# Seven half-size products for the own tokens' K and Q, and twelve heads kept in DRAM

**Profiler page.** How to read it: one execution, slowest core, us unless ns; L and a number is a source line. 1 busy time by engine, 2 the same in 40 slices (tenths; PEclk the granted TensorE clock), 3 DMA queues, 4 the chain that set the end, 5 groups by cost and what they waited for, 6 DMA issues and landing times.

```text
span 2151.9 us, 31696 instructions; the slowest of 8 cores (2129.4 to 2151.9 us)
## 1 busy us (share of the span) xinstructions
PE 2079.9 (97%) x11216; PEld 1082.6 (50%) x11216; DVE 1119.7 (52%) x1767; ACT 558.1 (26%) x817; POOL 206.9 (10%) x286
## 2 busy tenths in 40 slices
PE   4799999999999889899999999999999999999999
PEld 3556576675675634444444444444444444444444
DVE  4635455554554566555658566975755561121211
ACT  3543333434334232522222222222222200000000
POOL 0000000000000013011111111111111000001110
PEclk9999999999999999999999999999999999999999
DMA  8647566577567894656666676474454374455561
GB/s 200 195 72 110 105 114 110 96 123 112 101 109 131 158 170 134 167 98 125 129 129 118 128 130 125 80 155 85 79 88 89 104 195 139 77 109 126 92 143 40
DMA packets 245960, 257.61 MB, mean 120 GB/s; under 512 B 157872, under 2 KB 158128, under 8 KB 241840
## 3 DMA queue, kind: packets, MB, share of 16 engines
q0 software_dynamic: 73248, 152.06, 40.5%
q1 hardware_dynamic: 172272, 103.31, 19.8%
q10 hardware_dynamic: 288, 0.22, 0.1%
HBM read 323.44 MB, written 36.96 MB: 167 GB/s over the span
## 4 chain that ended last, share of the span: by engine, by line
PE 92%; DMA 5%; DVE 1%; ACT 1%; issue 1%; DVEq 0%; ACTq 0%; SPq 0%; POOLq 0%
PE ps L1122 35%; PE ps L1174 20%; PE ps L968 10%; PE ps L986 8%; PE ps L976 5%; PE ps L1051 3%; PE ps L1034 3%; PE ps L1004 2%; DMA arena<-arena 2%; PE ps L995 1%; PE ps L1139 1%; DMA arena<-x 1%; DMA arena<-wv 1%; PE ps L1071 1%; PE ps L962 1%; PE ps L1077 1%
## 5 line engine op out<-in xcount | busy, mean ns | idle before, releaser
L1122 PE MATMUL ps<-arena 128*128 128x512 bf16 x3472 | 759.6, 379 | 0.0
L1122 PEld LDWEIGHTS ps<-arena 128*128 128x128 bf16 x3472 | 339.7, 98 | 409.6 <-issue 0.2
L1174 PE MATMUL ps<-arena 128*128 128x512 bf16 x2032 | 438.7, 379 | 0.0
L1174 PEld LDWEIGHTS ps<-arena 128*128 128x128 bf16 x2032 | 198.8, 98 | 239.7
L1472 ACT ACTIVATE arena<-ps,arena 128x2048 bf16<-128x2048 f32 (+7 forms) x128 | 156.5, 1222 | 345.8 <-DVE arena L1246 345.8
L968 PE MATMUL ps<-arena 128*128 128x512 bf16 x1024 | 229.3, 379 | 0.0
L986 PE MATMUL ps<-arena 128*128 128x256 bf16 x1792 | 202.5, 273 | 0.0
L986 PEld LDWEIGHTS ps<-arena 128*128 128x128 bf16 x1792 | 175.3, 98 | 26.3
L1397 DVE TENSOR_TENSOR arena<-arena 128x2048 bf16<-128x2048 bf16 x48 | 56.6, 1221 | 247.7 <-PE ps L1174 247.7
L1246 DVE TENSOR_REDUCE arena<-ps 128x1 f32<-128x2048 f32 (+7 forms) x128 | 173.8, 1358 | 13.2
L968 PEld LDWEIGHTS ps<-arena 128*128 128x128 bf16 x1024 | 100.2, 98 | 116.7 <-issue 0.5
(11 more groups left out here) (81 smaller groups left out, 1559.0 us busy)
## 6 DMA issues: line engine op xcount, KB each, us to landing
arena<-w POOLq DMA_DIRECT2D x192, 512.0 KB, 7.2
arena<-x SPq DMA_DIRECT2D x15, 1024.0 KB, 13.1
arena<-wv POOLq DMA_DIRECT2D x8, 1024.0 KB, 8.7
arena<-wk POOLq DMA_DIRECT2D x8, 1024.0 KB, 8.7
arena<-wq POOLq DMA_DIRECT2D x8, 1024.0 KB, 10.5
wo_bf<-wo POOLq DMA_DIRECT2D x32, 256.0 KB, 4.3
arena<-x POOLq DMA_DIRECT2D x8, 1024.0 KB, 8.6
arena<-wo_bf POOLq DMA_DIRECT2D x16, 512.0 KB, 5.8
```

What stands on the lines that cost most here:

```text
L1122: ins = e.matmul(bank(dst), w[:, dc * 128:(dc + 1) * 128], m[:, dc, :], start=(i in (1, 5) and dc == 0), stop=(dc == 7), skip_group_check= ...
L1174: ins = e.matmul(bank(t), held[blocks[i]][:, t * 128:(t + 1) * 128], w[:, i * 512:(i + 1) * 512], start=(first and i == 0), stop=(kind == ...
```

**Timings so far.**

| | us |
|---|---|
| time, median of 3 runs | 2257.17 |
| lowest and highest | 2149.37, 2562.34 |
| profiled execution, its own time | 2153.4 |
| profiled execution, span of its slowest core | 2151.9 |
| spans of all cores in it | 2129.4 to 2151.9 |
| TensorE matmuls busy | 2079.9 (97%) |
| VectorE busy | 1119.7 (52%) |
| ScalarE busy | 558.1 (26%) |
| GpSimd busy | 206.9 (10%) |
| bytes moved by DMA | 257.61 MB, mean 120 GB/s |

**Reference program.**

```
x = L0_attn_query                                   # (4, 2048, 2048) f32
h = layernorm(x)
q, k, v = h@w_q + b_q, h@w_k + b_k, h@w_v + b_v      # 16 heads of 128
logits = q k^T / sqrt(128) - 1e10 * (1 - causal)
x = x + (softmax(logits) v) @ w_o + b_o
h = layernorm(x)
hidden = silu(h @ W1^T) * (h @ W3^T)                 # 8192 wide
hidden = fwht(hidden)                                # Walsh-Hadamard, normalised
out = x + hidden @ W2^T
```

**Modification.** The products of own tokens with the K and Q weights of pairs 1 to 7 are seen as products of 2 by 2 blocks: two halves of the model dimension (8 chunks of 128), two heads, two halves of the tokens. Instead of eight block products (8 matmuls each) there are seven (`M`), of sums and differences of the blocks, in the Winograd form. The sums of the inputs (`form_of`) are made once by GpSimd, one of them in place in `xlnT`; the sums of the weights are made for each pair, for K and for Q, by VectorE (`sum`), which also adds partial results (`U2`, `C22 of`). ScalarE copies one product out (`M5 copy`) and one from bank to bank (`M1 copy`). K of the other tokens stays as it was (4 units of 16 matmuls). V of the changed tiles uses changed weights (`v sum`). Four V tiles are done singly (`v`) in the upper half of bank 7. The memory for the sums comes out of `attnT`: heads 0 to 11 go through two places to DRAM and are loaded again at positions 104 to 109.

```diff
+PAIR_SLOTS = (
+    (("K", 0, 0),), (("K", 0, 1),), (("K", 1, 0),), (("K", 1, 1), ("M", "K", 5)),
+    (("v", 0), ("M", "K", 1)), (("v", 1), ("M", "K", 2), ("M", "K", 6)),
+    (("M", "K", 7), ("M", "K", 3)), (("M", "K", 4), ("M", "Q", 5), ("M", "Q", 1)),
+    (("v", 2), ("M", "Q", 2), ("M", "Q", 6)), (("v", 3), ("M", "Q", 7), ("M", "Q", 3)),
+    (("M", "Q", 4), ("V", 4, 5)), (("V", 6, 7),), (("V", 9, 11),), (("V", 13, 15),),
+    (("V", 8, 10),), (("V", 12, 14),))
...
     for pos in range(128):
...
+        g, p = pos // 16 + 1, pos % 16
+        kd = "K" if p < 7 else "Q"
+        if g < 8 and p in (6, 9):
+            o.add(("U2", g, kd))
         o.add(("max", pos), 2)
-        fs = [u for u in fillers(pos) if u[0] in ("V", "O14")]
-        for u in fs[:1]:
+        if g < 8 and p in (6, 9):
+            o.add(("sum", g, kd, 4))
+        fs = [u for u in fillers(pos) if u[0] in ("v", "V", "O14")]
+        if p != 10 or g == 8:
+            for u in fs[:1]:
+                o.add(u)
+            fs = fs[1:]
+        if g < 8 and p in (6, 9):
+            o.add(("C22 of", g, kd))
+        o.add(("norm", pos), 2)
+        for u in fs:
             o.add(u)
+        if g < 8:
+            for kd, i in {1: (("K", 1), ("K", 2)), 4: (("K", 3),), 6: (("Q", 1), ("Q", 2)),
+                          7: (("Q", 3),)}.get(p, ()):
+                o.add(("sum", g, kd, i))
+            if p == 13:
+                o.add(("v sum", g))
...
+        head_at = [12 + h % 2 if h < 12 else h for h in range(NH)]
+        own_t = [view(a * K, BF16, 8 * 512).rearrange("p (i c t) -> p i c t", i=4, c=8) for a in (67, 75, 83)]
+        own = [[xlnQ[:, 4 * q:4 * q + 4, 0, 8 * r:8 * r + 8, :] for q in range(2)] for r in range(2)]
+        form_of = {5: own_t[0], 6: own_t[1], 4: own_t[2], 7: own[0][1],
+                   1: own[0][0], 2: own[1][0], 3: own[1][1]}
...
             e.wait_ge(s_pe, pe[("Q", 0, 1, 1)])
             load_wq(1)
             e.wait_ge(s_pe, pe[("V0", 15)])
             load_wv(1)
             load_bo(0)
+            e.wait_ge(s_dve, dve[("ln outA", 14)])
+            e.wait_ge(s_act, act[("ln outB", 14)])
+            t1o, t2o, t4o = own_t
+            e.tensor_tensor(out=t1o, in0=own[0][1], in1=own[0][0], op=ALU.subtract).then_inc(s_form, 1)
+            e.wait_ge(s_form, 1)
+            e.tensor_tensor(out=t2o, in0=own[1][1], in1=t1o, op=ALU.subtract).then_inc(s_form, 1)
+            e.wait_ge(s_pe, pe[("Q", 0, 1, 1)])
+            e.tensor_tensor(out=own[0][1], in0=own[0][1], in1=own[1][1], op=ALU.subtract).then_inc(s_form, 1)
+            e.wait_ge(s_form, 2)
+            e.tensor_tensor(out=t4o, in0=own[1][0], in1=t2o, op=ALU.subtract).then_inc(s_form, 1)
...
+                if pos % 8 == 3 and pos > 8:
+                    spill_head(pos // 8 - 1)
...
+                if pos == 103:
+                    e.wait_ge(s_cast, 16 * 32)
+                    e.wait_ge(s_pe, pe[("M", 7, "K", 4)])
+                    load_wo(0, 0)
+                if pos == 104:
+                    load_wo(0, 1)
...
+                    load_heads(0)
+                if pos == 105:
+                    load_heads(1)
+                    e.wait_ge(s_pe, pe[("M", 7, "Q", 6)])
+                    load_heads(2)
+                if pos == 106:
+                    load_heads(3)
...
+                    load_wo(0, 2)
+                if pos == 107:
+                    load_wo(0, 3)
+                    load_heads(4)
+                if pos == 108:
+                    e.wait_ge(s_pe, pe[("v", 7, 3)])
+                    own_rows(1)
+                if pos == 109:
+                    load_heads(5)
...
+                elif kind == "M":
+                    _, g, kd, i = u
+                    b = BANK[u]
+                    if i in (5, 1):
+                        wait_out_of_bank(e, BEFORE[u])
+                    if i == 5:
+                        e.wait_ge(s_dve, dve[("sum", g, kd, 1)])
+                        e.wait_ge(s_form, 1)
+                        w = sum_a
+                    elif i == 1:
+                        e.wait_ge(s_wk if kd == "K" else s_wq, 16 * (g + 1))
+                        w = quarter(g, kd, 0, 0)
+                    elif i == 2:
+                        e.wait_ge(s_act, act[("M1 copy", g, kd)])
+                        w = quarter(g, kd, 0, 1)
+                    elif i == 6:
+                        e.wait_ge(s_act, act[("M1 copy", g, kd)])
+                        e.wait_ge(s_dve, dve[("sum", g, kd, 2)])
+                        e.wait_ge(s_form, 2)
+                        w = sum_b
+                    elif i == 7:
+                        e.wait_ge(s_dve, dve[("U2", g, kd)])
+                        e.wait_ge(s_dve, dve[("sum", g, kd, 3)])
+                        e.wait_ge(s_form, 3)
+                        w = quarter(g, kd, 1, 0)
+                    elif i == 3:
+                        e.wait_ge(s_dve, dve[("sum", g, kd, 4)])
+                        w = quarter(g, kd, 0, 1)
+                    else:
+                        e.wait_ge(s_dve, dve[("C22 of", g, kd)])
+                        e.wait_ge(s_form, 4)
+                        w = quarter(g, kd, 1, 1)
+                    for dc in range(8):
+                        ins = e.matmul(four(b), w[:, dc, :], form_of[i][:, :, dc, :],
+                                       start=(i in (1, 5) and dc == 0), stop=(dc == 7),
+                                       skip_group_check=True)
+                    ins.then_inc(s_pe, 1)
...
                     elif kind == "O14":
                         _, d, t = u
                         e.wait_ge(s_wo[d], 16 * 4)
+                        e.wait_ge(s_heads, 16 * 12)
```

More of the change, by code:

```diff
@@ L81, in fillers @@
         return [("O14", i // 4, i % 4) for i in ((7, 8) if p == 7 else () if p == 8 else (p,))]
-    first = p + sum(1 for q in TWO_UNITS if q < p)
-    return projections(g + 1)[first:first + (2 if p in TWO_UNITS else 1)]
+    return [(u[0], g + 1) + u[1:] for u in PAIR_SLOTS[p]]
 def weighted_at(pos):
@@ L236, in ring_of_units @@
             ring, r = late, 2
+        elif kind == "v":
+            bank[u] = 7
+            before[u] = last_v
+            last_v = u
+            continue
+        elif kind == "M":
+            kd, i = u[2], u[3]
+            b = {("K", 5): 5, ("K", 1): 6, ("Q", 5): 6, ("Q", 1): 5}.get((kd, i))
+            if b is not None:
+                bank[u] = b
+                before[u] = had.get(b)
+            else:
+                bank[u] = bank[u[:3] + ((1 if i in (2, 3) else 5),)]
+            if i in (3, 4):
+                had[bank[u]] = u
+            continue
         else:
@@ L462, in act_order @@
     for pos in range(128):
+        g, p = pos // 16 + 1, pos % 16
+        if g < 8:
+            if p == 4:
+                o.add(("M5 copy", g, "K"))
+            if p == 5:
+                o.add(("M1 copy", g, "K"))
+            if p == 7:
+                o.add(("C of", g, "K", 4))
+            if p == 8:
+                o.add(("M1 copy", g, "Q"))
         o.add(("exp", pos))
         for u in fillers(pos):
-            if u[0] in ("K", "Q"):
+            if u[0] == "K":
                 o.add(u)
+            elif u[0] == "M" and (u[3] in (2, 3) or u[2:] == ("Q", 4)):
+                o.add(("C of",) + u[1:])
+            elif u[0] == "M" and u[2:] == ("Q", 5):
+                o.add(("M5 copy", g, "Q"))
         for u in weighted_at(pos):
@@ L631, in build_nc @@
         s_bias = sem("bias")
+        s_form = sem("form")
+        s_att = [sem(f"att{i}") for i in range(2)]
+        s_heads = sem("heads")
         BIAS_BY_POOL = (6, 7, 4, 5)
@@ L668, in wait_bias, with quarter, dest, four @@
                 e.wait_ge(s_dve, dve[("bo", t, half)])
+        def quarter(g, kd, row, col):
+            w = wq_s if kd == "Q" else wk_1 if g == 1 else wk_s
+            return w[:, 8 * col:8 * col + 8, row * 128:(row + 1) * 128]
+        def dest(g, kd, row, col):
+            if kd == "Q":
+                return qT[g % 2][:, row, col * 512:(col + 1) * 512].rearrange("p (i t) -> p i t", i=4)
+            by_tile = kT[g % 2][:, row, :].rearrange("p (i two t) -> p i two t", two=2, t=128)
+            return by_tile[:, 4 * col:4 * col + 4, 0, :]
+        def four(b):
+            return bank(b).rearrange("p (i t) -> p i t", i=4)
         def wait_c21_used(e, v):
@@ L817, in gpsimd_program, with spill_head, load_heads @@
             load_bo(0)
-            cast = 0
+            e.wait_ge(s_dve, dve[("ln outA", 14)])
[8 more added lines that the diff above has]
+            e.tensor_tensor(out=t4o, in0=own[1][0], in1=t2o, op=ALU.subtract).then_inc(s_form, 1)
+            cast = 0
+            def spill_head(h):
+                e.wait_ge(s_act, act[("AV", h, 1)])
+                e.dma_start(out=att_hbm[h * 128:(h + 1) * 128, :],
+                            in_=attnT[:, head_at[h], :]).then_inc(s_att[h % 2], 16)
+            def load_heads(i):
+                for h in (2 * i, 2 * i + 1):
```

(114 more changed lines are left out.)

84 lines of the change are left out of this document (49 added, 35 removed).

**Outcome.** Change in run time: +3.3%.

| | before | after |
|---|---|---|
| ratio of times, 95% interval | 1 | 1.0331 [1.0246, 1.0415] |
| median of all runs, us | 2203.27 | 2339.62 |
| lowest, us | 2147.13 | 2212.55 |
| profiled execution, slowest core's span, us | 2151.9 | 2228.9 |

The account below looks back on a forecast made before the run. TensorE's work alone was taken to set the pace from 135 to 680 us. Minus 24 plus 14, about minus 10 us from 2153.4, gave 2143 us; expected 2142 us, range 2122 to 2165.

Parts of the forecast that it names:

- 14 us of new waits: Whole kernel: plus 4 us in the chains, plus 7 us for GpSimd's differences, plus 3 us for the heads' reload.
- GpSimd's four differences: First pair: each takes 9.5 us, the last ready after about 40 us, wanted after about 33; plus 7 us, once.
- The removed matmuls: K and Q of 7 pairs: 112 matmuls fewer at 0.216 us each, all on the path; minus 24 us.
- The stores of the heads: DMA queues: 3 MB out, called harmless, with no time added.
- The reload of the heads: Positions 104 to 109: 3 MB back in, just ahead of a stretch with full DMA engines; plus 3 us.
- Waits in the chains: K and Q products of 7 pairs: an estimated 0.3 us for each of 14 chains; plus 4 us.
- The collision feared: Head loads delay probability transposes and output weights: two or three 8 us stalls; with a longer start stall, near 2170 us.
- The named wait: Each chain: one product, third on changed weights, waits for scores, maximum and a sum inside one position; 0.3 us.

Follow-up runs that it names:

- the last kernel: Fourth weight sum and doubled V sum made earlier, on top of VectorE differences, no head traffic and later own rows; 1.0002 [0.9983, 1.0022] times the kernel before.

**Why the prediction was wrong.**

The forecast was about 10 us faster: 24 us of matmuls removed, 14 us of new waits. The kernel became 3.3% slower, about 71 us. The main cause is that the change took work from TensorE, which had no idle time between 135 and 680 us, and opened new waits on it worth about 95 us (71 + 24), where 14 were forecast. The largest single one is the hold that GpSimd's four differences put on VectorE: with the differences made by VectorE the kernel took 30 us less. Four steps of the forecast were mis-sized or left out.

- **The removed matmuls: right.** 112 matmuls of 0.216 us are 3.45 us in each of seven pairs. Slots with nothing new to wait for shrank by just this (position 10 of a pair, 8.51 us before and 6.74 after, has half a unit fewer: 8 matmuls, 1.73 us).
- **GpSimd's four differences, priced at 7 us: the largest miss.** The step asked only when the differences would be ready, and their duration was well estimated (9.5 us each forecast, 7.9 to 8.4 measured). It did not ask what they do to VectorE. While each ran, VectorE's bf16 sums and scalings from SBUF to SBUF stood still: sums of 0.69 us took 8.41 and 8.21, a normalisation of 0.29 took 5.96. The softmax of the third position and an eviction of K were held behind them, TensorE stood for 23.88 us, and its granted clock was 0.50 (the 1.2 GHz level) in the stretch from 160 to 180 us, after it had stood idle. The first pair took 110.0 us against 83.3 on cores 1 to 3. With the four differences made by VectorE, 2.29 us each and three of them before the first scores, the kernel was at 1.0191 times the kernel before and no longer at 1.0331: 30 us, with 19 us of uncertainty. The same step in kernels without head traffic (1.0249 against 1.0085) gives 35 us, with 12. The first pair, where the hold can be seen, became 20 us shorter in both; the rest of the gain lies in later stages and is not explained. The Trainium skill, SBUF — State Buffer, section "SBUF: two separate sides", says that VectorE and GpSimd share one pair of SBUF ports as an exclusive lock, held for a whole instruction by whichever starts first, and that on VectorE's side it concerns operations with two SBUF inputs, beside a GpSimd one that reads SBUF, or in a two-port performance mode. The trace agrees for the sums: the held sum ended 0.56 us after GpSimd's instruction, and the mask addition in PSUM kept its 0.42 us. In which mode the held single-input scalings ran no run here shows.
- **The stores of the heads, called harmless: wrong.** They are 3 MB in all, but they go out while the probabilities' transposes are under way. Pairs 2 to 6 took 87.5 us on average on cores 1 to 3 with them (one 93.4 on core 2, with a wait of 5.40 us for transposes) and 85.3 without stores and loads. Leaving out both was worth 18 us on the changed kernel (1.0331 to 1.0249, within its uncertainty) and 23 us, with 9 of uncertainty, on that with VectorE's differences (1.0191 to 1.0085).
- **The reload of the heads, priced at 3 us: of that order, but not the reason for most of the long last pair.** Leaving out the loads alone gave 5 us, within the uncertainty. The collision feared was real in part: a wait for transposes at the end of the pair, 6.4 to 17.5 us on four of six cores, was at most 2.8 us without the loads. But the last pair with fillers still took 94.8 us, against 85, with no head traffic at all and the differences on VectorE. The missing term was that shorter fillers move other things together. The last position of a pair went from 7.42 to 4.53 us, so the probabilities of that position were normalised 0.1 us behind the load of V's weights and no longer 3.4 us ahead of it; with own rows loaded right behind, transposes landed 21.1 us after issue (median of three on core 2) and not 5.6, and a weighted sum waited 10.88 us. With that load of own rows issued two positions later this wait, 2.2 to 10.9 us on six cores, was gone on all of them, and the pair took 87.3 us; the time fell by 7 us, within an uncertainty of 8.
- **Waits in the chains, priced at 4 us in all: the mechanism was right, the size off by more than five.** The named wait (a product for a weight sum behind scores and maximum) was there, 1.15 us and not 0.3, but only once a pair. Others were not counted: 0.88 us for the doubled V sum, 0.44 us for an exponential, 0.18 us in Q's chain. The cleanest pairs took 84.9 us where the removed matmuls alone would give 85.0 - 3.45 = 81.6: 3.3 us a pair, 23 us in seven. The four waits named make 2.65 of the 3.3. With the weight sum made ahead of the maximum and the doubled V sum ahead of the copies of V, pairs took 83.0 us and the time fell by 11 us, to 1.0002 [0.9983, 1.0022].

So of the 95 us about 30 go to VectorE's hold by GpSimd (20 of them seen in the first pair), about 23 to short waits in the seven pairs, about 20 to the head traffic, and some 7 to 10 to a collision of loads with transposes. That leaves some 15 us without a cause shown, and the cause of the other 10 of GpSimd's 30 is not shown either. These are differences of ratios: those that start from the changed kernel are good to 19 us, the others to 7 to 12. With all four causes taken out the kernel is level with the kernel before, not below it. Still open is the first pair, which took 86.6 us in the last kernel against 83.3 before; 3.73 us of it is one wait for an eviction of K, behind the fourth difference and two sums on VectorE. Whether a kernel that keeps its heads in DRAM can win was not tried: the kernels that came level with the one before leave out the heads' traffic, so their output projection reads other data for 12 heads.

**What to carry to other kernels.**

When the busiest engine has no idle time, its work is also the cover under which other chains run; take out a filler and look at each wait that it hid, down to the position, before counting the gain. Don't put long two-input GpSimd instructions on SBUF beside VectorE's SBUF work on the critical chain: here 32 us of GpSimd work cost 20 to 30 us of kernel, and on VectorE it took 2.29 us a piece. Place bulk loads and stores relative to the small DMA transfers that somebody waits for: moving one 1 MB load by two positions took a wait of 2.2 to 10.9 us out of every core.

**What the runs showed of the hardware.**

- Single-input VectorE scalings from SBUF to SBUF were held by GpSimd's two-input instruction too: a 128x2048 bf16 one took 2.35 us beside it and 0.75 us without, a 128x256 one 5.96 and 0.29 us. A reciprocal of 128x1 f32, also from SBUF to SBUF, was not held: 0.16 us beside it and without.
- GpSimd's four differences, issued one behind the other, let VectorE finish one held instruction for each of them: a scaling at 155.20 us, sums at 163.54 and 171.85.
- Transposes by DMA on a queue of their own were not sheltered from loads on GpSimd's: with two 1 MB loads beside them, issue to landing on core 2 had a median of 21.1 us and a maximum of 22.9, and not 5.6 and 11.9. On five other cores the medians in the same window were 3.7 to 20.3 us where they had been 3.8 to 4.7, and the maxima 14.3 to 22.9 where they had been 9.0 to 11.4.
